# Recommendation tower on one core: halves of look-ups alternate with all other work, and the last half's layers run tile by tile

### What does this kernel compute?

```python
# ids: [2048, 26]; 26 tables of 1,000 to 125,000 rows x 128; dense_x: [2048, 128]
e = stack([tbl_f[ids[:, f]] for f in range(26)], axis=1)            # gather
combined = concatenate([e, dense_x[:, None, :]], axis=1)            # [2048, 27, 128]
z = einsum('bfd,bgd->bfg', combined, combined)[:, TRIU_I, TRIU_J]   # 351 products per sample
h = concatenate([z, dense_x], axis=1)                               # [2048, 479]
h = maximum(h @ W_top1 + b_top1, 0)                                 # 512
h = maximum(h @ W_top2 + b_top2, 0)                                 # 256
y = h @ W_top3                                                      # 1
```

### What was edited?

- Field 9 is looked up in every half (before, not in halves 3, 5 and 7), and the first half looks up six fields instead of five. There are 278 gathers instead of 286, and 69 look-ups instead of 65; the four more have ten table parts each, so 80 look-up matmuls more.
- The order within a half: one half look-up, then one piece of other work, and so on. PSUM: two banks each for transposes and look-ups, two for the products (rounds of 16 quads instead of four of 8). Three rooms for masks instead of two, four for ids.
- The layers run in nine passes instead of eight. The last two passes have one tile (128 columns) each: tile 14's layers stand behind tile 15's products, tile 15's follow. The dense input's share of tile 15's first layer is multiplied ahead of both, into the banks that transposes and look-ups no longer need.
- The last tile's nine moves into `pairs` are issued by SyncE (six) and GpSimd (three) instead of three each by SyncE, GpSimd and ScalarE.

```diff
-ROUND = 8
+ROUND = 16
-FIRST = 5
-ALSO, ALSO_IN = 9, (3, 5, 7)
+FIRST = 6
+LOOKS = [(0, f) for f in LF[:FIRST]] + [(h, f) for h in range(1, HALVES) for f in LF]
+IDS = 4
+MASKS = 3
-FIRST_BATCHES = [(0, 3, 6, 9), (12, 15, 18, 21), (16, 19, 22, 25), (11, 14, 17, 20), (1, 4, 7), (13, 24)]
+FIRST_BATCHES = [(0, 3, 6, 9), (12, 15, 18, 21), (16, 19, 22, 25), (11, 14, 17, 20), (4, 7), (13, 24)]
 BATCHES = [(0, 3, 6), (12, 15, 18, 21), (16, 19, 22, 25), (11, 14, 17, 20), (4, 24)]
-ALSO_BATCHES = [(0, 3, 6, 9), (12, 16, 20, 24), (4, 11, 18, 25), (15, 17, 19, 21), (14, 22)]
-LAST_SP, LAST_POOL, LAST_ACT = BANDS[0::3], BANDS[1::3], BANDS[2::3]
+LAST_SP, LAST_POOL = BANDS[0::3] + BANDS[1::3], BANDS[2::3]
...
+    between = [[("G", a, r) for r in range(ROUNDS)] + pairs(), layer(0), layer(1), turn(b, 0), layer(2), turn(b, 1),
+               layer(3), turn(b, 2), layer(4) + turn(b, 3), turn(b, 4, 5) + [("S", h, KZ)], [("G", b, 0)], [("G", b, 1)],
+               turn(ahead, 0), layer(5), turn(ahead, 1), turn(ahead, 2), turn(ahead, 3) + layer(6), turn(ahead, 4)]
+    for some in between:
         yield from look()
+        yield from some
     yield from looks
...
-    for t in range(KZ):
-        yield "S", HALVES - 1, t
-    for u in range(USES):
-        yield "E", HALVES - 1, u
+    yield "D", LAST, 0
+    for p in (LAST - 1, LAST):
+        for t in range(KZ):
+            yield "S", p, t
+        for u in range(USES):
+            yield "E", p, u
+
+def width(p):
+    return HS if p < LAST - 1 else P
...
-        turn_ps = psum("turn_ps", [P, DEEP * P])
-        look_ps = psum("look_ps", [P, 2 * HS])
+        turn_ps = psum("turn_ps", [P, 2, 4 * P])
+        look_ps = psum("look_ps", [P, 2, 2 * HS])
...
-                if m > 0:
-                    pe.wait_ge(s_xt, m)
+                if m >= 2:
+                    pe.wait_ge(s_xt, m - 1)
...
-                if v >= 1 and e == 0:
-                    pe.wait_ge(s_look_taken, v)
+                if v >= 2 and e == 0:
+                    pe.wait_ge(s_look_taken, v - 1)
...
+            def dense_part(p):
+                pe.wait_ge(s_split, splits(p, 0))
+                pe.wait_ge(s_look_taken, len(LOOKS))
+                pe.wait_ge(s_xt, len(ALL_BATCHES))
+                cs = columns(p)
+                for n in range(N1):
+                    at = slice(n * P, (n + 1) * P)
+                    split_products(out_of(p, n), (w1_hi[:, KZ, at], w1_lo[:, KZ, at]),
+                                   (z_hi[:, KZ, cs], z_lo[:, KZ, cs]), True, False)
```

More of the change, by code:

```diff
@@ L58 @@
 PARTS = max(PART.values())
-FIRST = 5
-ALSO, ALSO_IN = 9, (3, 5, 7)
[L64 to L69, removed]
+FIRST = 6
+LOOKS = [(0, f) for f in LF[:FIRST]] + [(h, f) for h in range(1, HALVES) for f in LF]
+IDS = 4
+MASKS = 3
 ROOM_OF = {7: 5, 8: 6}
 BEFORE_WEIGHTS = 4
-UPPER_AT = {0: [2], 1: [3], 2: [4], 3: [5, 6], 4: [7]}
-LOWER_AT = {(0, 0): [1], (1, 0): [2], (2, 0): [3], (3, 0): [4], (3, 1): [5, 6], (4, 1): [7, 8]}
-FIRST_BATCHES = [(0, 3, 6, 9), (12, 15, 18, 21), (16, 19, 22, 25), (11, 14, 17, 20), (1, 4, 7), (13, 24)]
+UPPER_AT = {0: [2], 1: [3], 2: [4], 3: [5]}
+LOWER_AT = {(0, 0): [1], (1, 0): [2], (2, 0): [3], (3, 0): [4], (4, 0): [5], (5, 1): [6, 7, 8]}
+FIRST_BATCHES = [(0, 3, 6, 9), (12, 15, 18, 21), (16, 19, 22, 25), (11, 14, 17, 20), (4, 7), (13, 24)]
 BATCHES = [(0, 3, 6), (12, 15, 18, 21), (16, 19, 22, 25), (11, 14, 17, 20), (4, 24)]
-ALSO_BATCHES = [(0, 3, 6, 9), (12, 16, 20, 24), (4, 11, 18, 25), (15, 17, 19, 21), (14, 22)]
 RING = 6
-DEEP = max(len(b) for b in FIRST_BATCHES + BATCHES + ALSO_BATCHES)
+DEEP = max(len(b) for b in FIRST_BATCHES + BATCHES)
 def tile_batches(t):
-    return FIRST_BATCHES if t < HALF else ALSO_BATCHES if t // HALF in ALSO_IN else BATCHES
+    return FIRST_BATCHES if t < HALF else BATCHES
 ALL_BATCHES = [b for t in range(TILES) for b in tile_batches(t)]
 BANDS = list(range(NF, 0, -KZ))
-LAST_SP, LAST_POOL, LAST_ACT = BANDS[0::3], BANDS[1::3], BANDS[2::3]
+LAST_SP, LAST_POOL = BANDS[0::3] + BANDS[1::3], BANDS[2::3]
 GET_AFTER, GET_STEP = 4, 3
@@ L102 @@
 SPLITS = K1 + N1
+PASSES = HALVES + 1
+LAST = PASSES - 1
 assert sorted([f for b in BATCHES for f in b] + LF) == list(range(NF))
-assert sorted([f for b in ALSO_BATCHES for f in b] + looked_in(ALSO_IN[0])) == list(range(NF))
 assert sorted([f for b in FIRST_BATCHES for f in b] + LF[:FIRST]) == list(range(NF))
@@ L133, in first_steps @@
         yield "L", n, 1
-        if n != 2:
+        if n not in (2, 4):
             yield "T", 0, next(turns)
@@ L143, in half_steps, with layer, turn, pairs @@
     a, b = HALF * h, HALF * h + 1
+    ahead = HALF * (h + 1)
     looks = iter([("L", v, e) for v in looks_of(h + 1) for e in range(2)])
-    def mlp(u):
-        return [("E", h - 1, u)] if h > 0 else []
     def look():
         return [s for s in [next(looks, None)] if s]
-    for r in range(ROUNDS):
-        if h > 0 and r == ROUNDS - 1:
-            for t in range(KZ):
-                yield "S", h - 1, t
-        yield "G", a, r
-    for u in range(L20):
-        yield from look()
[L158 to L171, removed]
+    def layer(*us):
+        return [("E", h - 1, u) for u in us if h > 0]
+    def turn(t, *bs):
+        return [("T", t, i) for i in bs if t < TILES and i < len(tile_batches(t))]
+    def pairs():
+        return [("S", h - 1, t) for t in range(KZ) if h > 0]
+    between = [[("G", a, r) for r in range(ROUNDS)] + pairs(), layer(0), layer(1), turn(b, 0), layer(2), turn(b, 1),
+               layer(3), turn(b, 2), layer(4) + turn(b, 3), turn(b, 4, 5) + [("S", h, KZ)], [("G", b, 0)], [("G", b, 1)],
+               turn(ahead, 0), layer(5), turn(ahead, 1), turn(ahead, 2), turn(ahead, 3) + layer(6), turn(ahead, 4)]
+    for some in between:
+        yield from look()
+        yield from some
     yield from looks
-    yield from mlp(L30)
 def steps():
@@ L195, in sem @@
             return ctx.enter_context(nc.semaphore(name))
-        idx = sb("idx", [P, TILES, NF], I32)
+        idx = sb("idx", [P, 4, NF], I32)
         rows = sb("rows", [P, RING, DEEP, D])
@@ L203, in build, with score_row @@
         gram = sb("gram", [P, 2, NF, GROUPS])
-        sb("rest_of_early", [P, 2 * PARTS * 2 * D - 2 * NF * GROUPS])
+        whole = sb("whole", [P, 2, HS])
+        w3s = sb("w3s", [P, N2])
+        b1s = sb("b1s", [P, N1])
+        b2s = sb("b2s", [P, N2])
+        sb("rest_of_early", [P, 2 * PARTS * 2 * D - 2 * NF * GROUPS - 2 * HS - 2 * N2 - N1])
         products = nc.dram_tensor("products", (2, P, NF, GROUPS), F32, kind="Internal").ap()
-        whole = sb("whole", [P, 2, HS])
         h2 = whole
-        y_row = whole[0:1, 1, :]
+        def score_row(p):
+            return whole[0:1, 1, P:HS] if p == LAST - 1 else whole[0:1, 1, 0:width(p)]
         pairs = sb("pairs", [P, HALF * Q, KZ, GROUPS])
@@ L265, in build @@
         s_ids = [sem(f"s_ids{i}") for i in range(IDS)]
-        s_mask = [sem(f"s_mask{e}") for e in range(2)]
-        s_mask_used = sem("s_mask_used")
+        s_masks = sem("s_masks")
+        s_looked = sem("s_looked")
         s_zero = sem("s_zero")
@@ L286, in build, with half_no, out_of, columns @@
         s_out = sem("s_out")
+        def half_no(v, e):
+            return 2 * v + e
+        def out_of(p, u):
+            if p == LAST and u < L20:
+                return (look_ps, turn_ps)[u // 2][:, u % 2, 0:P]
+            return shared_ps[:, use_no(p, u) % 2, 0:width(p)]
+        def columns(p):
+            return slice(P, HS) if p == LAST else slice(0, width(p))
+        def uppers(p, t):
+            i = 0 if t == KZ else t + 1
+            return p * K1 + i + 1 if p < LAST else p * K1 + i
+        def splits(p, i):
+            if p == LAST and i == 0:
+                p = LAST - 1
+            return p * SPLITS + i + 1 if p < LAST else p * SPLITS + i
         def batch_no(t, b):
@@ L304, in by_sample, with pairs_of @@
             return x.rearrange("p (k q g) -> p k g q", k=HALF, q=Q)
+        def pairs_of(p, t):
+            at = {LAST - 1: slice(0, Q), LAST: slice(Q, HALF * Q)}.get(p, slice(0, HALF * Q))
+            return pairs[:, at, t, :]
         def use_no(h, u):
@@ L321, in load_idx @@
         def load_idx(sp, t):
-            sp.dma_start(idx[:, t, :], ids[t * P:(t + 1) * P, :]).then_inc(s_idx[t % 3], 16)
+            sp.dma_start(idx[:, t % 4, :], ids[t * P:(t + 1) * P, :]).then_inc(s_idx[t % 3], 16)
         def next_ids(sp, v):
-            sp.wait_ge(s_mask[1], v - IDS + 1)
+            sp.wait_ge(s_masks, half_no(v - IDS, 1) + 1)
             sp.sem_inc(s_load_open, 1)
@@ L371, in lay_out_pairs, with store_scores @@
                               by_row[t % 2, 0:top, :, top - n:top, :]).then_inc(done, 16)
-        def store_scores(sp, h):
-            sp.wait_ge(s_taken, use_no(h, L30) + 1)
+        def store_scores(sp, p):
+            sp.wait_ge(s_taken, use_no(p, L30) + 1)
             sp.sem_inc(s_load_open, 1)
```

(132 more changed lines are left out.)

21 lines of the change are left out of this document (9 added, 12 removed).

### What does the profiler show before the change?

One profiled execution on the slowest core, in us unless ns is written; L12 is line 12 of the kernel. 1 busy time (PEld: TensorE's weight loads), 2 busy tenths in 40 slices (PEclk: granted clock), 3 DMA queues, 4 the chain that ended last, 5 costly groups with the idle time before them and its releaser, 6 DMA issues.

```text
span 405.5 us, 14488 instructions
## 1 busy us (share of the span) xinstructions
PE 339.0 (84%) x6130; PEld 313.7 (77%) x6130; DVE 220.1 (54%) x653; ACT 158.6 (39%) x425; POOL 282.5 (70%) x298
## 2 busy tenths in 40 slices
PE   0672779988999799988999899979999999887346
PEld 0652668878989699968998898869998999686245
DVE  5496069764588456625578366726675557321011
ACT  2244343243433344243533443344424452445113
POOL 6777777777777777777777777777777777772110
PEclk9896568999999999999999999999999999999859
DMA  7988743454345442634335443635364443331200
GB/s 171 202 216 224 221 111 77 114 123 126 91 92 143 119 108 74 145 93 126 89 96 140 123 100 83 145 80 137 77 145 108 123 94 85 116 102 42 54 11 0
DMA packets 35840, 45.88 MB, mean 113 GB/s; under 512 B 18106, under 2 KB 27795, under 8 KB 35776
## 3 DMA queue, kind: packets, MB, share of 16 engines
q1 hardware_dynamic: 26197, 25.86, 22.6%
q0 software_dynamic: 9424, 19.05, 21.9%
q10 hardware_dynamic: 155, 0.05, 0.0%
HBM read 38.10 MB, written 6.82 MB: 111 GB/s over the span
## 4 chain that ended last, share of the span: by engine, by line
PE 75%; issue 6%; ACT 6%; DMA 5%; DVE 5%; POOL 1%; POOLq 0%; SPq 0%; DVEq 0%; ACTq 0%
PE look_ps L504 33%; PE gram_ps L523 16%; PE turn_ps L488 6%; PE shared_ps L530 6%; PE shared_ps L531 6%; PE shared_ps L532 6%; DVE masks L737 3%; DMA rows<-in_tbl,idx 2%; ACT xt L629 2%; ACT xt L619 2%; PE shared_ps L560 2%; DVE table_lo L724 1%; DMA xt<-in_tbl 1%; DMA pairs<-products 1%; DMA products<-gram 1%
## 5 line engine op out<-in xcount | busy, mean ns | idle before, releaser
L470 POOL DMA_INDIRECT rows<-in_tbl,idx x286 | 278.6, 974 | 88.6 <-issue 83.2
L737 DVE TENSOR_SCALAR masks<-ids_b,row_no 125x256 fp32r<-125x256 int32 x570 | 178.3, 377 | 62.5 <-PE look_ps L504 59.7
L504 PE MATMUL look_ps<-masks,table_hi 125*128 125x256 f32 x570 | 157.0, 308 | 18.3 <-DVE table_lo L724 12.5
L504 PE MATMUL look_ps<-masks,table_lo 125*128 125x256 f32 x570 | 147.0, 290 | 1.4 <-issue 1.4
L504 PEld LDWEIGHTS look_ps<-masks,table_hi 125*128 125x128 f32 x570 | 112.8, 198 | 25.8 <-issue 13.4
L504 PEld LDWEIGHTS look_ps<-masks,table_lo 125*128 125x128 f32 x570 | 113.3, 199 | 1.6 <-issue 1.6
L523 PEld LDWEIGHTS gram_ps<-xt 128*26 128x26 f32 x4096 | 62.8, 148 | 23.0 <-issue 12.4
L523 PE MATMUL gram_ps<-xt 128*26 128x26 f32 x4096 | 69.1, 220 | 13.6 <-issue 11.3
L488 PE MATMUL turn_ps<-ident,rows 128*128 128x128 f32 x286 | 47.7, 285 | 19.3 <-ACT xt L619 16.2
L619 ACT COPY xt<-turn_ps 128x512 f32<-128x512 f32 (+2 forms) x82 | 43.7, 533 | 31.4 <-PE turn_ps L488 31.3
L488 PEld LDWEIGHTS turn_ps<-ident,rows 128*128 128x128 f32 x286 | 33.8, 146 | 22.5 <-issue 18.2
(11 more groups left out here) (38 smaller groups left out, 187.6 us busy)
## 6 DMA issues: line engine op xcount, KB each, us to landing
ids_b<-in_ids_t SPq DMA_DIRECT2D x65, 125.0 KB
products<-gram SPq DMA_DIRECT2D x15, 416.0 KB, 3.0
rows<-in_tbl,idx POOLq DMA_INDIRECT x286
xt<-in_tbl SPq DMA_DIRECT2D x4, 560.0 KB
stage<-in_tbl SPq DMA_DIRECT2D x3, 448.0 KB
dense_x<-in_dense_t SPq DMA_DIRECT2D x8, 128.0 KB, 2.5
early<-in_tbl SPq DMA_DIRECT2D x2, 448.0 KB
stage<-in_w1z SPq DMA_DIRECT2D x1, 768.0 KB
```

The costliest lines, as they stand in the source:

```text
L470: pool.indirect_dma_start(rows[:, m % RING, k, :], None, tables[f], bass.IndirectOffsetOnAxis(ap=idx[:, t, f:f + 1], axis=0),).then_inc(s_ ...
L504: last = nc.tensor.matmul(look_ps[:, 0:HS], (table_hi, table_lo)[part][:, table_at[f] + e * PART[f] + k, :], masks[:, e, k, :], start=firs ...
L737: last = nc.vector.tensor_scalar(masks[:, e, k, :], ids_b[:, v % IDS, :], row_no[:, row_kind[LOOKED[f]], at:at + 1], None, ALU.is_equal)
```

### How fast was the old version?

| what | value |
|---|---|
| time, median of 3 runs | 409.28 us (408.06 to 409.62) |
| profiled execution | 407.33 us |
| its span | 405.5 us |
| mean granted TensorE clock | 0.945 of full speed |
| PE busy | 339.0 us (84%) |
| VectorE busy | 220.1 us (54%) |
| ScalarE busy | 158.6 us (39%) |
| GpSimd busy | 282.5 us (70%), 298 instructions |
| chain that ended last | PE 75%, issue 6%, ACT 6%, DMA 5%, DVE 5% |

### Faster or slower?

The edit cost 2.2% of the run time.

The changed kernel took 417.51 us (median of 4 runs, 414.23 to 419.69) against 409.45 us (408.06 to 412.56): ratio 1.0216, 95% interval 1.0158 to 1.0273. It is about 2% slower, 8 us, and the whole interval lies above 1. (A ratio here can differ by up to 0.4 points from the quotient of the two medians.) The profiled execution spans 417.0 us against 405.5 us.

The account below looks back on a forecast made before the run. GpSimd's gathers were taken to bound the middle and the end, as long as TensorE kept up: 409.3 - 10.0 (gathers) + 3.0 (TensorE) - 3.0 (tail) = 399.3 us. Predicted 399.5 us, range 391 to 409.

Parts of the forecast that it names:

- Eight gathers fewer, 10 us earlier at 1.25 us each: Middle of the kernel: GpSimd issues gathers without a pause, so removing 8 at 1.25 us ends it 10.0 us earlier.
- TensorE fails to hide 3 us: Middle: TensorE gets some 9 us more work, mostly hidden in idle time; 3 us charged, later first products included.
- The tail gives back 4 us, less 1: Tail after the last moves into `pairs`: narrower remaining layers save 4 us, less 1 for wider last copy and SyncE's moves.
- Half to all of the 0.12 us: Tail layers: a 128-column matmul takes half to all of 0.12 us, which gives back 2 to 6 us.
- Tile 14's layers keep TensorE at work while the moves are under way: Tail: tile 14's layers occupy TensorE during the last moves into `pairs`; part of the 2 to 6 us given back.
- Afterwards 60 matmuls on 128 columns remain instead of 72 on 256: Tail, after the last moves into `pairs`: 60 narrow matmuls are left, not 72 wide; part of the 2 to 6 us.
- The prediction's own way to a slower kernel: Tail: 128-column matmuls run at plain fp32's rate, 0.25 us each, giving 413 us with TensorE behind; chance of slower 0.13.

### Why was the prediction wrong?

The forecast was 399.5 us, in 391 to 409; 417.5 was measured. It added up four terms.

- **Eight gathers fewer, 10 us earlier at 1.25 us each; TensorE fails to hide 3 us.** Right in kind, and over-sized by about 2 us. With the layers' last half put back into one pass, which leaves the whole body changed, the kernel took 403.8 us, 1.1% less than before, some 5 us, against 7 forecast. Putting field 9's six gathers back on top of that cost 4.3 us again, of 7.5 that six times 1.25 us would give. With them back the kernel stood at a ratio of 0.9999, so moving field 9 from the gathers to the look-ups accounts for the body's gain; what the other two gathers fewer, the new order, the second banks and the third mask room do by themselves was not separated, and together they show no gain. TensorE was busy 48.3 to 48.5 us in three of four stretches of 50 us between 110 and 310 us, against about 47 before.
- **The tail gives back 4 us, less 1. This is the step that failed**, by some 15 us and in its sign: from the last tile's products leaving the chip to the end it took 37.9 us instead of 25.4. The main cause of the measured outcome is the tile-by-tile tail: undone alone, it brings 417.5 down to 403.8 us. It failed in four ways.
  - *"Half to all of the 0.12 us" for a 128-column matmul.* It is nearly all of it: 0.112 us from start to start at full clock against 0.117 for 256 columns, and 0.213 against 0.213 at half clock. So two passes are 132 matmuls where one had 72, plus 12 for the dense share, and nothing is saved by their width. The Trainium skill, "TensorE: Matmul & The Clock Gate", section "Back-to-back issue gap", has the gap of an isolated matmul as columns over clock, plus 2.5 ns at full clock: by it 107 ns (half clock) and 56 ns (full) at 128 columns, estimates from the page's formula. For a stream of weight loads and matmuls it gives about 81 ns at 128 columns. The trace is near the formula at 256 columns (213 and 109 ns by the page, 213 and 117 measured) and not at 128, where these matmuls, on operands of the type fp32r, take twice the formula's figure, and at full clock 1.4 times the 81 ns; the measurement decides.
  - *"Tile 14's layers keep TensorE at work while the moves are under way."* They did for 5.5 us only. Their second relu overwrites the buffer in which the scores of the pass before lie, whose store stood behind six moves on SyncE's queue; ScalarE waited 4.66 us, TensorE 3.33. With a score row of its own the kernel took 408.4 us, 9 less.
  - *"Afterwards 60 matmuls on 128 columns remain instead of 72 on 256."* When the wait was over, 96 remained, 36 of tile 14 and 60 of tile 15. Even with the streams wide and a score row of its own, tile 15's first layer started some 4 us after the moves had ended, behind tile 14's pass, and the stretch from the products leaving to the end was 25.2 us, no shorter to speak of than the 25.4 before.
  - *That TensorE would be at full clock, which the 0.12 us takes for granted.* After that wait its granted clock was 0.50 for all of the last 27 us, and the 96 narrow matmuls took 0.213 instead of 0.112 us: 96 x 0.10 = 9.6 us. The width made the difference: with the same matmuls and waits but 256 columns streamed, the clock came back after 6 us and the kernel took 407.9 us. Without the wait but with narrow streams the clock still fell, after some 9 us of nearly unbroken narrow work and the third layer, and stayed down for 14 us. With both repaired it never fell, and the kernel took 402.0 us.

Of the tail's 12.5 us, the wait's removal alone gives back 7.5, the wide streams alone 7.2, both 12.7, each read from one trace. Each alone gives part of the lost clock back; with both no window of the tail was below full clock.

The prediction's own way to a slower kernel named the right place and the wrong mechanism: narrow matmuls at the rate of plain fp32, 0.25 us each. At full clock they took 0.112 us. The 0.21 us a matmul in the changed kernel's tail looks like a second rate of narrow matmuls; that 256 columns also take 0.213 us at half clock, in the kernel before, shows that it is the clock.

Why the changed kernel's body ended 3 to 6 us later in its one trace (379.1 us) than in others with the same body (373 to 376 us) was not settled; 2 to 4 us of it stood already at the last gather (365.3 against 361.7 to 363.8 us). The tail does not hang on it: the changed kernel with the layers' weights loaded earlier ended its body at 375.2 us and still needed 37.7 us to the end, at half clock.

### What carries over to other kernels?

Cutting a pass into narrower ones to overlap it adds matmuls, and unless a narrow matmul is cheaper each costs as much as a wide one, so the overlap has to pay for all of them: take the start-to-start time at both widths from a trace, at the same granted clock, and count matmuls, not columns. A tail that is cut finer also adds hand-overs: look for buffers that the earlier piece reuses while their store waits in a queue behind the last piece's moves. And where two engines are both near their limit, moving work from the one to the other can return less than its price, here 4.3 of 7.5 us.

### What did the runs show that was not expected?

- Matmuls on fp32r operands with 128 weight columns start 0.112 us apart on 128 columns and 0.117 us on 256 at 2.4 GHz, 0.213 and 0.213 us at 1.2 GHz. Whether the weight load ahead of each matmul or the stream itself sets that floor, no run separates. In the third layer, with one weight column, the width did count: four matmul records took 1.02 us on 256 columns and 0.60 us on 128, at full clock.
- With 128-column streams TensorE went down to 1.2 GHz and stayed there for 14 to 27 us of near-unbroken work, in three kernels: the changed one, the one with a score row of its own, and the one with the weights loaded earlier. With 256-column streams it rose again within 6 us (the changed kernel with wide streams, the kernel before, the one with one last pass) or never fell (wide streams and a score row of its own). Streaming columns that nobody reads made the kernel 2% faster.
